# First mixer: value rows through float32r products, written transposes, and another share of products on GpSimd

### Which function is being tuned?

```python
q, k, v = qkv[:, :, 0], qkv[:, :, 1], qkv[:, :, 2]          # from x + conv(x)
q, k = _apply_rope(q, sin, cos), _apply_rope(k, sin, cos)
q_phi, k_phi = jax.nn.elu(q) + 1.0, jax.nn.elu(k) + 1.0
kv = k_phi[..., :, None] * v[..., None, :]
kv_prefix = jnp.cumsum(kv, axis=1)
k_prefix = jnp.cumsum(k_phi, axis=1)
num = jnp.einsum('bthd,bthdm->bthm', q_phi, kv_prefix)
denom = jnp.sum(q_phi * k_prefix, axis=-1, keepdims=True)
attn = num / (denom + 1e-06)
```

### Which lines change?

The replicated weight `w_vrep` is gone. The values are projected once a chunk (`V`, a float32 product with `w_sq[:, 7]`); ScalarE copies them into a float32r tile `v_high`; TensorE subtracts `v_high` from the same bank with a product with minus the identity; ScalarE copies what is left into `v_low`. Each row product is then two float32r products, the 0/1 matrix `spread` with `v_high` and with `v_low`. GpSimd makes `spread` and `negative` at the start. The products with the identity that turned tiles (R, X) become transposes. VectorE multiplies features 0, 2 and 4, GpSimd the other five, where each had four. To make room, three buffers lie in kept tiles, and the loads of `wk` and `wq` move into the next stage, whose waits are raised to match.

```diff
@@ -186,11 +187,13 @@
 
         stats, mv, rstd = keep["stats"], keep["mv"], keep["rstd"]
         vare, std, newt, nmr = (sb(n + "0", [P, NT]) for n in ("vare", "std", "newt", "nmr"))
-        w_dw, w_sq = sb("w_dw", [P, 3]), sb("w_sq", [P, 7, D])
-        late_taps = sb("taps0", [P, 2, D])
+        w_dw, w_sq = sb("w_dw", [P, 3]), sb("w_sq", [P, 8, D])
+        late_taps = keep["wq"][:, 0:2 * D].rearrange("p (k d) -> p k d", k=2)
         taps = [w_sq[:, 0, :], late_taps[:, 0, :], late_taps[:, 1, :]]
         b_gate = sb("b_gate", [P, 1])
-        w_vrep = sb("w_vrep", [P, MD, P])
+        spread = sb("spread0", [P, MD, P], F32R)
+        negative = sb("negative0", [P, P], F32R)
+        v_high, v_low = sb("v_high0", [P, 2, CW], F32R), sb("v_low0", [P, 2, CW], F32R)
 
         cos, sin = keep["angle"], t0["s_tok"][:].rearrange("p n d -> p (n d)")
         sel = sb("sel0", [P, MD + 1, P])
@@ -201,15 +204,14 @@
         rdiff, rexp, cand, onehot, OH3, MV3, rmax, rsum, val, r1, cmax, vparts, vparts_b = (t0[n] for n in (
             "rdiff", "rexp", "cand", "onehot", "OH3", "MV3", "rmax", "rsum", "val", "r1", "cmax", "vparts", "vparts_b"))
         phi = sb("phi0", [P, 2, 2, CW])
-        delta = sb("delta0", [P, 2, CW])
-        gate = sb("gate0", [P, 2, CW])
+        delta, gate = (keep[n][:].rearrange("p (k w) -> p k w", k=2) for n in ("wk", "wpos"))
         vs = sb("vs0", [P, 2, CW])
         kv = sb("kv0", [P, 3, CW])
         cum = sb("cum0", [P, 3, CW])
         last = sb("last0", [P, MD + 1])
         z = sb("z0", [P, 3, CW])
         inv, inv_rep = sb("inv0", [P, TPC * MH]), sb("inv_rep0", [P, CW])
-        den, attn, og = sb("den0", [P, CW]), sb("attn0", [P, CW]), keep["pair_w"]
+        den, attn, og = sb("den0", [P, CW]), keep["wq"][:, CW:2 * CW], keep["pair_w"]
 
         def banks(name, n):
             return [ctx.enter_context(nc.psum_tensor(f"{name}{i}", [P, CW], F32)) for i in range(n)]
@@ -242,9 +245,9 @@
         parts, quarters, tops, scales = t0["parts"], t0["quarters"], t0["tops"], t0["scales"]
         w1_all = t0["w1"][:].rearrange("p n d -> p (n d)")
         w1_high, w1_low = keep["xT"][:, 0:T].bitcast(F16)[:, 0:T], keep["xT"][:, 0:T].bitcast(F16)[:, T:2 * T]
-        order = [("T", 0), ("T", 1), ("Y", 0), ("T", 2), ("K", 0), ("KS", 0), ("T", 3), ("Q", 0), ("QS", 0), ("G", 0)]
+        order = [("T", 0), ("T", 1), ("Y", 0), ("T", 2), ("K", 0), ("KS", 0), ("T", 3), ("V", 0), ("Q", 0), ("QS", 0), ("G", 0)]
         for c in range(0, NC + 1):
-            for k, cc in (("Y", c + 1), ("K", c + 1), ("KS", c + 1), ("Q", c + 1), ("R", c - 1), ("QS", c + 1),
+            for k, cc in (("Y", c + 1), ("K", c + 1), ("KS", c + 1), ("V", c + 1), ("Q", c + 1), ("R", c - 1), ("QS", c + 1),
                           ("G", c + 1), ("O", c - 1), ("X", c - 1)):
                 if 0 <= cc < NC:
                     order.append((k, cc))
@@ -276,7 +279,7 @@
             return MD * c + m if 0 <= u < UNITS and m < MD else None
 
         def by_vector(v):
-            return v % 2 == 0
+            return v % MD in (0, 2, 4)
 
         def products_before(v):
             return sum(not by_vector(k) for k in range(v))
@@ -303,13 +306,13 @@
                 sp.dma_start(x_tok[:, a, :], dram["x"].rearrange("(n p) d -> p n d", p=P)[:, a, :]).then_inc(s_x[c], 16)
             for dst, src in ((ident, "ident"), (w_dw, "w_dw"), (w_sq, "w_sq")):
                 sp.dma_start(dst[:], dram[src]).then_inc(s_w, 16)
-            for dst, src in ((cos, "cos0"), (sin, "sin0"), (w_vrep, "w_vrep"), (b_gate, "b_gate")):
-                sp.dma_start(dst[:], dram[src]).then_inc(s_table, 16)
+            for dst, src in ((cos, "cos0"), (sin, "sin0"), (z[:, 0:2, :], "spread0"), (b_gate, "b_gate")):
+                sp.dma_start(dst if src == "spread0" else dst[:], dram[src]).then_inc(s_table, 16)
             for name in FIRST_WEIGHTS:
                 sp.dma_start(t0[name][:], dram[name]).then_inc(s_rows, 16)
             sp.dma_start(sel[:], dram["sel0"]).then_inc(s_rows, 16)
 
-            for name in ("wq", "wk", "wv", "bq"):
+            for name in ("wv", "bq"):
                 sp.dma_start(keep[name][:], dram[name]).then_inc(s_later, 16)
             sp.dma_start(keep["wo"][:, 1:, :], dram["wo"]).then_inc(s_later, 16)
             for name in LATER:
@@ -340,8 +343,15 @@
                     wait_out(pe, ("Y", c))
                     project(("K", c), 3, x1T[:, span(c, 1)])
                     project(("KS", c), 4, x1T[:, span(c, 1)])
+                elif m == 2:
+                    project(("V", c), 7, x1T[:, span(c, 1)])
                 elif m == 3:
                     project(("Q", c), 1, x1T[:, span(c, 1)])
+                    if c == 0:
+                        pe.wait_ge(s_pad, 3)
+                    pe.wait_ge(s_vh, c + 1)
+                    pe.matmul(bank(("V", c))[:], negative[:], v_high[:, c % 2, :], start=False, stop=True,
+                              skip_group_check=True).then_inc(s_vr0, 1)
                 elif m == 4:
                     project(("QS", c), 2, x1T[:, span(c, 1)])
                 elif m == 5:
@@ -362,7 +372,7 @@
                     begin(("R", c))
                     for i in range(TPC):
                         at = slice(i * P, (i + 1) * P)
-                        ins = pe.matmul(bank(("R", c))[:, at], inv_rep[:, at], ident[:], start=True, stop=True)
+                        ins = pe.transpose(bank(("R", c))[:, at], inv_rep[:, at], ident[:])
                     ins.then_inc(s_g, 1)
                 elif m == 6:
                     if c == NC - 1:
@@ -373,21 +383,26 @@
                     begin(("X", c))
                     for i in range(TPC):
                         at, t = slice(i * P, (i + 1) * P), slice(1 + c * CW + i * P, 1 + c * CW + (i + 1) * P)
-                        pe.matmul(bank(("X", c))[:, at], x1T[:, t], ident[:], start=i == 0, stop=False, skip_group_check=True)
+                        pe.matmul(bank(("X", c))[:, at], x1T[:, t], ident[:], start=i == 0, stop=False, is_transpose=True,
+                                  skip_group_check=True)
                     wait_out(pe, ("O", c))
                     for i in range(TPC):
                         at = slice(i * P, (i + 1) * P)
-                        ins = pe.matmul(bank(("X", c))[:, at], og[:, at], ident[:], start=False, stop=True,
+                        ins = pe.matmul(bank(("X", c))[:, at], og[:, at], ident[:], start=False, stop=True, is_transpose=True,
                                         skip_group_check=True)
                     ins.then_inc(s_g, 1)
 
             def rows(v):
 
                 c, m = divmod(v, MD)
-                wait_out(pe, ("Y", c))
+                if v == 0:
+                    pe.wait_ge(s_pad, 2)
+                if m == 0:
+                    wait_out(pe, ("V", c))
                 if v >= 2:
                     pe.wait_ge(s_vout[v % 2], v // 2)
-                pe.matmul(V[v % 2][:], w_vrep[:, m, :], x1T[:, span(c, 1)], start=True, stop=True).then_inc(s_vr, 1)
+                pe.matmul(V[v % 2][:], spread[:, m, :], v_high[:, c % 2, :], start=True, stop=False)
+                pe.matmul(V[v % 2][:], spread[:, m, :], v_low[:, c % 2, :], start=False, stop=True).then_inc(s_vr, 1)
 
             def sums(u):
 
@@ -440,8 +455,6 @@
                 if u == SC * (NC - 1):
                     spin(("R", NC - 2), 2)
                 if value(u + 3) is not None:
-                    if u == -3:
-                        pe.wait_ge(s_table, TABLES)
                     rows(value(u + 3))
                 if 0 <= u - 2 < UNITS:
                     if u == 2:
@@ -472,7 +485,15 @@
                     if c == 0:
                         wait_out(act, ("Y", c))
                         act.activation(x1T[:, 0:1], x1T[:, 1:2], ACT.Copy).then_inc(s_shift, 1)
-                elif m in (4, 7):
+                elif m == 3:
+                    wait_sum(act, ("V", c))
+                    if c >= 2:
+                        act.wait_ge(s_vr, MD * (c - 1))
+                    act.activation(v_high[:, c % 2, :], bank(("V", c))[:], ACT.Copy).then_inc(s_vh, 1)
+                if m == 4:
+                    act.wait_ge(s_vr0, c + 1)
+                    out(("V", c), act.activation(v_low[:, c % 2, :], bank(("V", c))[:], ACT.Copy))
+                if m in (4, 7):
                     j = KEY if m == 4 else QUERY
                     act.wait_ge(s_sum, 2 * c + j + 1)
 
@@ -599,6 +620,11 @@
                 pool.tensor_tensor(z[:, u % 3, :], cum[:, u % 3, :], phi[:, c % 2, QUERY, :], ALU.mult).then_inc(s_z, 1)
 
             pool.memset(xnT[:, 0:2], 0.0).then_inc(s_pad, 1)
+            pool.wait_ge(s_w, WLOAD)
+            pool.wait_ge(s_table, TABLES)
+            pool.tensor_copy(spread[:], z[:, 0:2, :].rearrange("p k (m j) -> p (k m) j", j=P)).then_inc(s_pad, 1)
+            pool.tensor_scalar(negative[:], ident[:], -1.0, None, ALU.mult).then_inc(s_pad, 1)
```

(22 more changed lines are left out.)

### What does the profiler show before the change?

One profiled execution on the slowest core, in us unless ns is written; L12 is line 12 of the kernel. 1 busy time (PEld: TensorE's weight loads), 2 busy tenths in 40 slices (PEclk: granted clock), 3 DMA queues, 4 the chain that ended last, 5 costly groups with the idle time before them and its releaser, 6 DMA issues.

```text
span 1181.7 us, 28658 instructions
## 1 busy us (share of the span) xinstructions
PE 1132.6 (96%) x10445; PEld 744.0 (63%) x10445; DVE 870.6 (74%) x2171; ACT 695.3 (59%) x1386; POOL 835.1 (71%) x1111
## 2 busy tenths in 40 slices
PE   5999999999979999999999999999999999999998
PEld 2444566678736666666666666666676666566666
DVE  6878778613786886786689689778868867866663
ACT  4354353356335666577566656666666666766665
POOL 1877332202444988978888898898879879888897
PEclk9999899999989999999999999999999999999999
DMA  8200010113034220302312031140213204023001
GB/s 330 123 1 1 1 46 19 50 49 99 19 70 89 70 46 14 83 6 46 76 26 46 20 81 28 21 86 15 47 31 71 46 2 91 10 46 67 17 2 37
DMA packets 74896, 60.00 MB, mean 51 GB/s; under 512 B 38978, under 2 KB 69314, under 8 KB 73668
## 3 DMA queue, kind: packets, MB, share of 16 engines
q1 hardware_dynamic: 73732, 56.08, 19.2%
q0 software_dynamic: 1024, 2.09, 0.6%
HBM read 19.76 MB, written 4.72 MB: 21 GB/s over the span
## 4 chain that ended last, share of the span: by engine, by line
PE 68%; ACT 2%; DVE 1%; issue 1%; POOL 0%; POOLq 0%; DVEq 0%
PE S L2051 10%; PE S L2052 10%; PE S L2053 10%; PE A L2041 9%; PE O L2066 7%; PE O L2068 4%; PE M L2032 2%; PE M L2009 2%; PE M L2010 2%; PE M L2011 2%; PE O L2073 2%; PE O L2071 2%; PE O L2074 2%; PE M L2026 1%; ACT prob L2294 1%
## 5 line engine op out<-in xcount | busy, mean ns | idle before, releaser
L1792 POOL TENSOR_TENSOR plow<-prob 128x512 f16<-128x512 f32 (+3 forms) x640 | 591.0, 936 | 91.8 <-ACT prob L2294 66.1
L2294 ACT ACTIVATE prob<-S,keep_sigma 128x512 f32<-128x512 f32 (+3 forms) x640 | 393.4, 622 | 248.4 <-PE S L2053 244.2
L2408 DVE CUSTOM_DVE_ANT_0 junk<-A,mask_rows,part 128x512 bf16<-128x512 f32 (+3 forms) x384 | 247.2, 644 | 78.1 <-PE A L2041 58.8
L2051 PE MATMUL S<-rows 97*128 97x512 f16 (+3 forms) x640 | 223.0, 348 | 4.0 <-ACT prob L2294 3.7
L2052 PE MATMUL S<-rows 96*128 96x512 f16 (+3 forms) x640 | 222.3, 347 | 0.0
L2041 PE MATMUL A<-rows 96*128 96x512 f16 (+3 forms) x640 | 221.0, 346 | 1.3 <-DVE part L2408 1.0
L2053 PE MATMUL S<-rows 96*128 96x512 f16 (+3 forms) x640 | 220.7, 345 | 0.0
L2066 PE MATMUL O<-V,prob 128*128 128x129 f16 x1494 | 195.1, 220 | 0.0
L2068 PE MATMUL O<-V,plow 128*128 128x65 f16 x1494 | 186.3, 193 | 0.0
L2405 DVE TENSOR_REDUCE part<-A 128x1 f32<-128x512 f32 x192 | 131.3, 684 | 46.3 <-PE A L2041 44.4
L2066 PEld LDWEIGHTS O<-V,prob 128*128 128x128 bf16 x1494 | 138.0, 97 | 23.0
(11 more groups left out here) (413 smaller groups left out, 2204.5 us busy)
## 6 DMA issues: line engine op xcount, KB each, us to landing
rows<-stage_rows SPq DMA_DIRECT2D x64, 256.0 KB, 3.4
V<-stage_v SPq DMA_DIRECT2D x16, 516.0 KB, 4.4
W<-in_W SPq DMA_DIRECT2D x2, 2048.0 KB, 13.1
shifted<-turned SPq DMA_DIRECT2D x32, 128.0 KB, 2.2
rows<-stage_pos SPq DMA_DIRECT2D x64, 64.0 KB, 3.2
w<-in_w SPq DMA_DIRECT2D x2, 1024.0 KB, 10.4
xe_rows<-zero SPq DMA_DIRECT2D x1, 1280.0 KB, 6.0
ye_rows<-xe SPq DMA_DIRECT2D x5, 256.0 KB, 3.1
```

Source lines behind the costliest of these rows:

```text
L1792: pool.tensor_tensor(plow[:, k % PB, 0:w], full, full.bitcast(BF16).rearrange("p (q e) -> p q e", e=2)[:, :, 1], ALU.subtract).then_inc(s_ ...
L2051: pe.matmul(out[:, 0:w], kh[0:KR, k0:k1], qh[0:KR, q0:q1], start=True, stop=False, skip_group_check=True)
L2294: act.activation(prob[:, k % PB, 0:w], S[k % 2][:, 0:w], ACT.Exp, scale=sigma[:, 2 * p + h:2 * p + h + 1]).then_inc(s_exp, 1)
L2408: dve.tensor_tensor_reduce(junk[:, g % 2, 0:w], A[g % 2][:, 0:w], add, -1.0, before, ALU.add, ALU.min, out).then_inc(s_max, 1)
```

### What were the times without the change?

| | before |
|---|---|
| median of 3 runs | 1179.3 us |
| the profiled execution's own time | 1183.48 us |
| its span in the profile | 1181.7 us |
| TensorE busy (matmul) | 1132.6 us, 96% |
| TensorE's weight loads | 744.0 us, 63% |
| VectorE busy | 870.6 us, 74% |
| ScalarE busy | 695.3 us, 59% |
| GpSimd busy | 835.1 us, 71% |
| mean granted TensorE clock | 0.991 |

### What was expected?

TensorE was taken to set the pace, with GpSimd the nearest limit after the change. Four chunks at 2.4 us save about 9.5 us, less about 2 us at the start: net 7.5 us less, 1171.8 us, range 1165.5 to 1178.

### Did it help?

The kernel needs nearly the same time, 0.40% more.

The changed kernel takes 1184.63 us (median of 10 runs, 1181.18 to 1187.57), the kernel before 1179.22 us in the same measurement (10 runs). The ratio is 1.0040, 95% interval 1.0028 to 1.0051: slower by 0.4%, where 7.5 us less had been forecast.

The account below looks back on a forecast made before the run.

Parts of the forecast that it names:

- TensorE sets the pace: First mixer, chunks 1 and 2: TensorE busy 24.21 and 25.71 of 26.50 and 27.20 us, so it bounds them.
- What TensorE loses: Each mixer chunk: 0.5 us saved on each of eight row products, 4 us, plus 1 us from twelve written transposes.
- GpSimd has 22 us a chunk and becomes the nearest limit, so chunks of about 24 us: Mixer chunks: with one more product GpSimd has about 22 us of work; each chunk gets 2.5 us shorter.
- About 2 us given back at the start: Ahead of the first scan: ScalarE's high and low copies and GpSimd's spread matrix delay the key, about 2 us lost.
- The load of two weights costs nothing: Loading two weights moves to a stage in which the DMA engines idle, at no cost in time.
- The way to the other side: Rival, each mixer chunk: TensorE waits about 3 us for V's bank, saving gone, about 1182 us; no separate chance given.

### Why was the prediction wrong?

The main cause of the measured 0.4% is where GpSimd's fifth product went. GpSimd got features 1, 3, 5, 6 and 7; the last three fall in consecutive beats (a beat is the step in which each engine does its part of one unit), from the one in which it also makes the sum for the key to the one ahead of the sum for the query. With VectorE on features 2, 4 and 6 in place of 0, 2 and 4, and nothing else changed, the kernel took 1174.38 us (0.9948 of before, interval 0.9933 to 0.9964) instead of 1184.63 us (1.0040, interval 1.0028 to 1.0051). With four products on GpSimd, feature 6 back on VectorE, it took 1177.78 us (0.9965, interval 0.9949 to 0.9981). So it is the product of feature 6 that costs; a fifth product as feature 0 does not. All these kernels have the same TensorE products and written transposes, so neither makes the difference between them.

Point by point:

- **TensorE sets the pace.** Half right. It had been read from a busy time of 24.21 and 25.71 us in chunks of 26.50 and 27.20 us, with VectorE and GpSimd at 23.03 us at most. In chunk 1 the three engines lie within 5% of each other, so there is no single bound; only in chunk 2 is TensorE 3 us ahead. Without the fifth product the change was worth 0.35%, 4 us, and with the other placement 0.52%, 6 us, where 7.5 us had been forecast. Two idle products ahead of each row product, about 0.45 us, left the change at 1185.07 us, where a TensorE that sets the pace would have made it about 1199 us.
- **What TensorE loses.** The pair of float32r products costs 0.47 us by its starts, and where tiles are turned, 16 transpose records stand in place of 32 product records (2.9 us for 4.4 us). The sizes were sound; but 1.08 us for a float32 product, a group's busy time over its count, is too much, as its two records start 0.43 us apart. The relief is 3.1 us a chunk on the rows, not the 4 us of the prediction.
- **GpSimd has 22 us a chunk and becomes the nearest limit, so chunks of about 24 us.** This is the step that failed: the chunks lasted 26.95, 26.87 and 25.53 us. The step added up GpSimd's work over a chunk and compared it with the length of a chunk. Before the change GpSimd was already busy for 23.03 us of chunk 1 with four products, and a fifth of 1.27 us makes 24.3 us (24.74 us measured). More than that, products are bound to beats: early in a chunk GpSimd waits for value rows it cannot have yet (11.9 us in the mixer, 8.5 us of it for feature 3 in three of the chunks), and in the middle seven instructions run from 59.75 to 68.4 us without a gap. What is late there cannot be made up with the idle time ahead of it.
- **What being late did.** At the end of chunk 1 TensorE waited 2.45 us for VectorE's product and its granted clock was 0.50 behind it (1.2 GHz), where with four products it waited 1.53 us and kept 1.00. Over the whole mixer its waits for other engines come to 14.1 us, against 13.0 us with four products and 11.1 us with the other placement. VectorE's phi, the elementwise result that its products need, took 1.61 us there, beside GpSimd's products back to back, instead of 0.68 us, and 2.85 us in the trace with idle products in the last chunk. The timed runs have a mean granted clock of 0.989 against 0.993 before, 4.8 us more of the span not granted; within the runs of one kernel a microsecond not granted goes with 0.85 us of time, so about 4 us go with that, as cause or as effect. With the other placement the clock is 0.994. At the end of the last chunk, where TensorE is the pace, a stretch took 7.89 us at 0.57 of the clock, 5.44 us at 0.72 with four products, and 6.56 us at 0.59 before the change.
- **About 2 us given back at the start.** Right: the first scan came at 28.89 us instead of 26.89 us. Chunk 0 made up 1.7 us of it.
- **The load of two weights costs nothing.** Nothing in the traces speaks against it: from the mixer's last scan on, the changed kernel was not slower.
- **The way to the other side.** The prediction's strongest rival had TensorE wait about 3 us a chunk while the V bank is held through two copies and a subtraction. The direction was foreseen, and its 1182 us was near the time by luck (its own terms, 9.5 us saved, 12 us of hops and 2 us at the start, give 1183.8 us). In the trace TensorE waits 1.4 us in all for the low copy, and the variant with four products keeps that hold and is faster than before. Leaving the low values out gave about 5 us, but it also takes away a product a unit, so the hops alone are not priced.

What stays open is the split between the blocked phi, the other waits and the clock. Making GpSimd wait for phi gave 1182.05 us (1.0021, interval 1.0004 to 1.0038), which is not told apart from the change itself; and TensorE's waits for VectorE's products come to 6.7 us in the traces of the change and of the variant with four products alike, so the blocked phi is the weakest of the three. Filling TensorE with idle products brought the clock to 0.994 and the time to 1185.07 us: the clock could not be bought back for free, and its share is not shown. Giving feature 6 to GpSimd costs 0.2% on the kernel before (1182.29 us, ratio 1.0020, interval 1.0001 to 1.0038) and 0.75% on the changed one; why is not shown. A guess is that the slower rows of before kept TensorE busy through the same waits: it waited 5 us in the mixer then, and 14 us after the change.

### What carries over to other kernels?

When work moves to an engine that runs in a fixed order, price the beats that it lands in, not the sum over the period, and try the other placements of the same count before giving it up: here the choice of three features was worth 0.9%. Where several engines are within a tenth of each other, expect little from relief of the busiest alone: with four products on GpSimd the trace shows chunks 1 and 2 shorter by 0.2 and 1.8 us, where TensorE had been 1.2 and 3.0 us ahead of the next engine. A TensorE that waits for others can pay twice, once for the wait and once for the clock, so look at the granted clock of many runs and not of one trace.

### What did the runs show of the hardware?

- A phi of VectorE, with two SBUF inputs, that started 0.2 us into a GpSimd product ended 0.55 us behind that product's end in one trace (1.61 us) and 0.55 us behind the end of the next one in another (2.85 us), against 0.68 us undisturbed. GpSimd had no gap between the two products in either; which of the two happens is open. Even a 128x1 sum of two SBUF tiles took 1.12 us under a GpSimd product.
- Between two runs of the kernel before, the granted clock went from 0.990 to 0.997 and the time from 1184.96 to 1178.18 us. The Trainium skill, page "TensorE: Matmul & The Clock Gate" (section "What's actually happening"), names two levels, 1.2 and 2.4 GHz, and activity as what releases the slower. The traces agree with the two levels: two records of a sum took 1.02 us where the granted clock was 1.00, and 1.91 us from 76.17 us on, where it was 0.50. In that stretch the clock came back while TensorE was busy.
- The mean granted clock of the runs does not follow TensorE's work alone: 0.993 before, 0.989 with float32r rows, 0.988 without the low values as well, but 0.994 with the same TensorE work as the change and another share of products on GpSimd. Two more products of 0.23 us a unit brought 0.994 too.
